# Head attention with score products of 32 rows, two maxima a tile, and the low halves on GpSimd

### Which function is being tuned?

```python
# layer 1 (k = 0 in the kernel)
def _feature_map(x, fm_w, fm_b):
    z = jnp.einsum('nshd,ed->nshe', x, fm_w) + fm_b
    return jnp.concatenate([jnp.exp(z), jnp.exp(-z)], axis=-1)
v, k, q = (_feature_map(x, fm_w, fm_b) for x in (v, k, q))
scores = jnp.einsum('nqhd,nkhd->nhqk', q, k) / jnp.sqrt(jnp.float32(EMBED))
attn = jax.nn.softmax(scores, axis=-1)
out = jnp.einsum('nhql,nlhd->nqhd', attn, v)
# layer 2 (k = 1)
scores = jnp.einsum('bqhd,bkhd->bhqk', Q, K) / jnp.sqrt(jnp.float32(HEAD_DIM))
attn = jax.nn.softmax(scores, axis=-1)
out = jnp.einsum('bhqk,bkhd->bqhd', attn, V).reshape(B, Sd, E)
```

### Which lines change?

The block-diagonal keys become compact: each band of 32 rows holds its own heads only, two for each half of the features in the first attention and four in the second. Eight products a tile, each on 32 rows and 154 columns, replace four (first attention) or three (second) on 128 rows. Bands 0 and 1 are issued alternately to banks 5 and 6, then TensorE waits for them and issues band 3 to the same two banks, then band 2 to bank 7. VectorE takes one maximum and one subtraction over banks 5 and 6 (12 heads) and one over bank 7 (4 heads). ScalarE writes the f16 high half of chunks 0 to 3 and an f32 copy of all ten chunks; GpSimd casts chunks 4 to 9 to f16 and makes all three low halves.

```diff
-        kblk1 = sb("kblk1", [P, B, HEADS, CTX])
+        kblk1 = sb("kblk1", [P, B, 2, 2, CTX])
-        kblk2 = sb("kblk2", [P, B, HEADS, CTX])
+        kblk2 = sb("kblk2", [P, B, QUAD, CTX])
# GpSimd
-                    for j, (c0, c1) in ((1, (4, 8)), (2, (8, CHUNKS))):
-                        pool.wait_ge(sem("prF"), 2 * i + j)
-                        if j == 1 and t >= 2:
+                    for j, (c0, c1) in enumerate(((0, 4), (4, 8), (8, CHUNKS))):
+                        pool.wait_ge(sem("prF"), 3 * i + j + 1)
+                        if j == 0 and t >= 2:
                             pool.wait_ge(sem("pv_ps"), i - 1)
+                        if j:
+                            link(pool.tensor_copy(prT[:, t % 2, 0, c0 * P:c1 * P], prF[:, c0 * P:c1 * P]))
                         pool.tensor_tensor(prT[:, t % 2, 1, c0 * P:c1 * P], prF[:, c0 * P:c1 * P],
                                            prT[:, t % 2, 0, c0 * P:c1 * P], ALU.subtract)\
...
# TensorE: scores(t)
-                    for j, (h0, h1) in enumerate(BANK_HEADS):
...
+                    def band(r, ps, at_ps, part):
+                        at_r = slice(ROWS * r, ROWS * r + ROWS)
+                        keys = kb[at_r, b, part, :, :] if k == 0 else kb[at_r, b, 2 * part:2 * part + 2, :]
+                        return mm(bank[ps][:, at_ps * n:at_ps * n + n], qf[at_r, b, part if k == 0 else 0, q], keys)
+
+                    if t:
+                        pe.wait_ge(sem("sh"), 2 * (NT * k + t - 1) + 1)
+                    for part in range(2):
+                        lower = band(0, 5, part, part)
+                        upper = band(1, 6, part, part)
+                    lower.then_inc(sem("bands"), 1)
+                    upper.then_inc(sem("bands"), 1)
+                    pe.wait_ge(sem("bands"), 2 * (NT * k + t + 1))
+                    band(3, 5, 2, 0)
+                    band(3, 6, 2, 1).then_inc(sem("sc_ps"), 1)
+                    if t:
+                        pe.wait_ge(sem("sh"), 2 * (NT * k + t - 1) + 2)
+                    band(2, 7, 0, 0)
+                    band(2, 7, 1, 1).then_inc(sem("sc_ps"), 1)
# ScalarE: turned(t, j)
-                    act.activation(prT[:, t % 2, 0, c0 * P:c1 * P], bank[2 + j][:, 0:(c1 - c0) * P], ACT.Copy)\
-                        .then_inc(sem("prT"), 1)
-                    if j:
-                        if t:
-                            act.wait_ge(sem("prT_lo_pool"), 2 * (i - 1) + j)
...
+                    if j == 0:
+                        act.activation(prT[:, t % 2, 0, c0 * P:c1 * P], src, ACT.Copy)
+                    if t:
+                        act.wait_ge(sem("prT_lo"), 3 * (i - 1) + j + 1)
+                    act.activation(prF[:, c0 * P:c1 * P], src, ACT.Copy).then_inc(sem("prF"), 1)
# VectorE: shift(t)
+                    for j in range(2):
+                        dve.wait_ge(sem("sc_ps"), 2 * i + j + 1)
+                        nb, nh = (2, 6) if j == 0 else (1, QUAD)
+                        s_ps = psum[:, 5 + 2 * j:5 + 2 * j + nb, 0:nh * CTX].rearrange("p b (h k) -> p b h k", k=CTX)
+                        h = slice(12 * j, 12 * j + nb * nh)
+                        top_of = mx[:, t % 2, h].rearrange("p (b h) -> p b h", b=nb)
+                        link(dve.tensor_reduce(top_of, s_ps, AX.X, ALU.max))
...
-                def low(t):
...
-                    tt(prT[:, t % 2, 1, 0:4 * P], bank[2][:, :], prT[:, t % 2, 0, 0:4 * P], ALU.subtract)\
-                        .then_inc(sem("prT_lo"), 1)
```

More of the change, by code:

```diff
@@ L23 @@
 SPAN = 3
-BANK_HEADS = ((0, 6), (6, 11), (11, 16))
+ROWS = 32
+QUAD = 4
 E1, F1 = 8, 512
@@ L58 @@
     "pack_b": [("w1T", 4 * D), ("w2T", 4 * D), ("b1", 4)],
-    "pack_c": [("mask8", HEADS), ("mask16", 8), ("fm", HD), ("fmb", 1), ("sign", 1), ("fcT", 2 * D),
+    "pack_c": [("mask8", HEADS), ("mask_pair", 2), ("mask_quad", 4), ("fm", HD), ("fmb", 1), ("sign", 1), ("fcT", 2 * D),
                ("vmask", CHUNKS * SPAN), ("r1T", E1), ("Wk", D), ("Wv", D)],
@@ L66 @@
 LAYOUTS = {name: layout(parts) for name, parts in PACKS.items()}
-ROWS = [("gx", 4), ("gf", 4), ("ob", D), ("b2", D), ("fmb_row", D), ("fcb", D), ("r1b", E1), ("bo", D),
+ROW_PARTS = [("gx", 4), ("gf", 4), ("ob", D), ("b2", D), ("fmb_row", D), ("fcb", D), ("r1b", E1), ("bo", D),
         ("gamma", D), ("beta", D), ("db", D)]
-ROW_AT, ROW_LEN = layout(ROWS)
+ROW_AT, ROW_LEN = layout(ROW_PARTS)
 def build(nc, x_in, packs, rows_in, gate1, up1, down1, gate2, up2, down2, sel_in, token_rows, result_rows,
@@ L123, in build @@
         yT = sb("yT", [P, B, S])
-        bank = [ctx.enter_context(nc.psum_tensor(f"bank{i}", [P, 512], F32)) for i in range(8)]
+        psum = ctx.enter_context(nc.psum_tensor("psum", [P, 8, 512], F32))
+        bank = [psum[:, i, :] for i in range(8)]
         arena = sb("arena", [P, 9728])
@@ L401, in head_att @@
                     i = NT * k + t
-                    for j, (c0, c1) in ((1, (4, 8)), (2, (8, CHUNKS))):
-                        pool.wait_ge(sem("prF"), 2 * i + j)
-                        if j == 1 and t >= 2:
+                    for j, (c0, c1) in enumerate(((0, 4), (4, 8), (8, CHUNKS))):
+                        pool.wait_ge(sem("prF"), 3 * i + j + 1)
+                        if j == 0 and t >= 2:
                             pool.wait_ge(sem("pv_ps"), i - 1)
+                        if j:
+                            link(pool.tensor_copy(prT[:, t % 2, 0, c0 * P:c1 * P], prF[:, c0 * P:c1 * P]))
                         pool.tensor_tensor(prT[:, t % 2, 1, c0 * P:c1 * P], prF[:, c0 * P:c1 * P],
                                            prT[:, t % 2, 0, c0 * P:c1 * P], ALU.subtract)\
-                            .then_inc(sem("prT_lo_pool"), 1)
+                            .then_inc(sem("prT_lo"), 1)
             def halves(v, vs, ready, n):
@@ L457, in _ @@
                 for b in range(B):
-                    pool.tensor_tensor(kblk1[:, b, 8 * g:8 * g + 8, :], along(kf[:, g, b * CTX:(b + 1) * CTX], 8),
-                                       over(w("mask16"), CTX), ALU.mult).then_inc(sem("kblk"), 1)
+                    pool.tensor_tensor(kblk1[:, b, g, :, :], along(kf[:, g, b * CTX:(b + 1) * CTX], 2),
+                                       over(w("mask_pair"), CTX), ALU.mult).then_inc(sem("kblk"), 1)
             pool.wait_ge(sem("k2"), 1)
             for b in range(B):
-                pool.tensor_tensor(kblk2[:, b, :, :], along(k2T[:, b * CTX:(b + 1) * CTX], HEADS),
-                                   over(w("mask8"), CTX), ALU.mult).then_inc(sem("kblk"), 1)
+                pool.tensor_tensor(kblk2[:, b, :, :], along(k2T[:, b * CTX:(b + 1) * CTX], QUAD),
+                                   over(w("mask_quad"), CTX), ALU.mult).then_inc(sem("kblk"), 1)
             norm(2)
@@ L508, in norm_T @@
                     if l in (3, 5):
-                        pe.wait_ge(sem("sh"), 3 * NT * (l // 2))
+                        pe.wait_ge(sem("sh"), 2 * NT * (l // 2))
                     for t in range(TPB):
@@ L656, in scores @@
                         pe.wait_ge(sem("qf"), 2 * (b + 1) if k == 0 else 2 * B + b + 1)
-                    for j, (h0, h1) in enumerate(BANK_HEADS):
-                        i = 3 * (NT * k + t) + j
-                        if t:
[L660 to L669, removed]
+                    q = slice((t % TPB) * P, (t % TPB) * P + P)
+                    n = QUAD * CTX // 2
+                    def band(r, ps, at_ps, part):
[16 more added lines that the diff above has]
+                    band(2, 7, 1, 1).then_inc(sem("sc_ps"), 1)
                 def turned(t):
@@ L675, in turned @@
                         if t:
[L676 to L679, removed]
+                            pe.wait_ge(sem("prF"), 3 * (i - 1) + j + 1)
                         for c in range(c0, c1):
@@ L689, in products @@
                     for c in range(CHUNKS):
[L690 to L693, removed]
+                        if c % 4 == 0:
+                            pe.wait_ge(sem("prT_lo"), 3 * i + c // 4 + 1)
                         h = first_head(c)
@@ L751, in logits @@
                 pe.wait_ge(sem("yT"), B * (3 + 2 * k) + b + 1)
-                pe.wait_ge(sem("prT_lo"), NT * (k + 1))
-                pe.wait_ge(sem("prF"), 2 * NT * (k + 1))
+                pe.wait_ge(sem("prF"), 3 * NT * (k + 1))
                 for t in range(TPB):
@@ L1083, in probs @@
                         act.wait_ge(sem("pr_pad"), 1)
[L1084 to L1087, removed]
+                    act.wait_ge(sem("sh"), 2 * i + 1 + j // 2)
+                    pairs = sh[:, 0:12, :].rearrange("p (b u h) k -> p b u (h k)", b=2, u=3)
+                    here = pr[:, t % 2, 0:KEYS]
+                    n = QUAD * CTX
+                    if k == 0:
+                        heads = here.rearrange("p (g r x) -> p r g x", g=2, r=4)
+                        heads = (heads[:, 0:2, :, :], heads[:, 3, :, :], heads[:, 2, :, :])[j]
```

(33 more changed lines are left out.)

### What does the profiler show before the change?

The page is one execution under the profiler, slowest core; times in us unless marked ns, Lnnn a source line. Parts: engine busy times, 40 slices in busy tenths (PEclk is TensorE's granted clock), DMA queues, the critical chain, the costliest instruction groups (busy, mean ns, idle before and its releaser), DMA issues.

```text
span 398.9 us, 6473 instructions
## 1 busy us (share of the span) xinstructions
PE 290.0 (73%) x2117; PEld 223.0 (56%) x2117; DVE 239.7 (60%) x746; ACT 150.7 (38%) x343; POOL 157.7 (40%) x183
## 2 busy tenths in 40 slices
PE   4969589997651999999917899662698933774533
PEld 3544336886540899999813577652376632552213
DVE  3573756997575154563366999675133217458876
ACT  2425217887212223232311688621254410410361
POOL 2349331333403377756314134420567532503102
PEclk9996859998855799999965999865699985555556
DMA  8980000000112677776230000010212210000001
GB/s 271 427 356 2 0 0 2 2 2 1 54 53 84 208 221 242 231 246 211 76 112 0 2 2 1 2 47 8 39 34 54 49 55 25 0 2 1 0 0 53
DMA packets 17988, 31.64 MB, mean 79 GB/s; under 512 B 2402, under 2 KB 9572, under 8 KB 17316
## 3 DMA queue, kind: packets, MB, share of 16 engines
q1 hardware_dynamic: 15524, 26.24, 19.4%
q0 software_dynamic: 2432, 4.99, 4.6%
HBM read 26.63 MB, written 4.59 MB: 78 GB/s over the span
## 4 chain that ended last, share of the span: by engine, by line
PE 43%; DVE 30%; issue 9%; DMA 6%; POOL 6%; ACT 4%; SPq 0%; DVEq 0%; POOLq 0%; ACTq 0%
PE bank L494 36%; DVE arena L1254 6%; DVE mx L1360 5%; PE bank L512 3%; DMA arena<-token_rows,row_from 3%; DVE stats L1265 3%; POOL result_rows L442 2%; POOL arena L427 2%; ACT yT L1003 1%; DVE y L1274 1%; DMA x<-x_in 1%; POOL rstd L375 1%; PE bank L681 1%; DVE hmx L1728 1%; DMA arena<-result_rows 1%
## 5 line engine op out<-in xcount | busy, mean ns | idle before, releaser
L1254 DVE TENSOR_TENSOR arena<-arena,bank 128x512 f32<-128x512 f32 (+1 forms) x38 | 23.6, 620 | 56.3 <-PE bank L494 55.4
L406 POOL TENSOR_TENSOR arena<-arena 128x512 f16<-128x512 f32 (+1 forms) x32 | 28.6, 915 | 61.2 <-ACT arena L1101 61.2
L427 POOL DMA_INDIRECT arena<-token_rows,row_from x38 | 37.0, 974 | 38.7 <-DVE row_from L1494 27.8
L442 POOL DMA_INDIRECT result_rows<-arena,row_to x38 | 37.5, 987 | 34.8 <-DVE arena L1522 29.4
L512 PE MATMUL bank<-pack_a_sb,y 128*128 128x128 f32 x64 | 17.1, 409 | 37.9 <-DVE y L1274 35.8
L494 PE MATMUL bank<-kblk,arena 128*128 128x385 f32 (+3 forms) x112 | 41.7, 517 | 1.6 <-ACT arena L1070 0.9
L1152 ACT ACTIVATE arena<-bank 128x512 f32<-128x512 f32 (+1 forms) x38 | 20.7, 544 | 47.8 <-PE bank L494 47.8
L494 PE MATMUL bank<-d_sb,arena 128*128 (+1 forms) x274 | 37.2, 276 | 1.8 <-DVE arena L1522 1.8
L1003 ACT ACTIVATE yT<-bank 128x512 f32<-128x512 f32 x16 | 9.6, 598 | 69.6 <-PE bank L512 69.6
L512 PEld LDWEIGHTS bank<-pack_a_sb,y 128*128 128x128 f32 x64 | 11.0, 180 | 43.7 <-issue 37.3
L494 PEld LDWEIGHTS bank<-d_sb,arena 128*128 128x128 f32 (+1 forms) x274 | 33.6, 192 | 2.7 <-issue 2.7
(11 more groups left out here) (270 smaller groups left out, 604.4 us busy)
## 6 DMA issues: line engine op xcount, KB each, us to landing
g_ring<-gate SPq DMA_DIRECT2D x23, 256.0 KB
u_ring<-up SPq DMA_DIRECT2D x23, 256.0 KB
d_sb<-down SPq DMA_DIRECT2D x1, 2048.0 KB, 14.4
d_sb<-down SPq DMA_DIRECT2D x1, 1536.0 KB, 23.0
token_rows<-y SPq DMA_DIRECT2D x6, 256.0 KB, 2.2
g_sb<-gate SPq DMA_DIRECT2D x1, 1408.0 KB, 17.1
u_sb<-up SPq DMA_DIRECT2D x1, 1408.0 KB, 19.8
pack_d_sb<-pack_d SPq DMA_DIRECT2D x1, 1175.0 KB, 10.0
```

The lines of the kernel that those rows point to most:

```text
L406: pool.tensor_tensor(prT[:, t % 2, 1, c0 * P:c1 * P], prF[:, c0 * P:c1 * P], prT[:, t % 2, 0, c0 * P:c1 * P], ALU.subtract)\
L427: pool.indirect_dma_start(xsl[:, s % XR, :], None, token_rows[k], row_of(row_from, s))\
L442: pool.indirect_dma_start(result_rows[k], row_of(row_to, s), ysl[:, s % YR, :], None)\
L1254: return dve.tensor_tensor(o, a, b, op)
```

### How fast was the old version?

| | |
|---|---|
| median of 3 runs | 402.32 us (400.63 to 403.01) |
| profiled execution: own time / span | 400.68 us / 398.9 us |
| granted TensorE clock, mean of the span | 0.793 |
| busy: PE, DVE, ACT, POOL | 290.0, 239.7, 150.7, 157.7 us |
| chain that ended last | PE 43%, DVE 30%, issue 9%, DMA 6%, POOL 6%, ACT 4% |
| maximum of 5 heads, 385 elements (L1360) | 0.55 us |
| maximum of 6 heads, 462 elements (L1360) | 0.63 us |
| subtraction of 385 and of 462 elements | 0.56 and 0.64 us |
| stretch 82.14 to 91.95, two tiles: PE, DVE, ACT, POOL busy | 9.81, 9.50, 7.70, 3.77 us of 9.81 |

### What did the forecast say?

The prediction took GpSimd's 4.1 to 4.2 us a tile as the limit, with a period of 4.25 us in both attentions. Sum: 402.3 - 3.9 - 0.6 + 3.0 - 0.3, about 400.5 us, range 395.5 to 406.5.

### What happened to the run time?

Change in run time: +3.4%.

The changed kernel takes 415.59 us (median of 4 runs, 411.98 to 417.58) where the kernel before takes 401.65 us in runs on the same chip; the ratio is 1.0335, with a 95% interval of 1.0242 to 1.0427. It is 13.9 us slower. Its four executions fall into two pairs: 411.98 and 413.70 us with a granted TensorE clock of 0.781 and 0.779 over the span, 417.48 and 417.58 us with 0.755 and 0.750.

The account below looks back on a forecast made before the run.

Parts of the forecast that it names:

- Products on different groups of 32 rows overlap and save 0.6 us of TensorE's time a tile: TensorE's scores in both head attentions: 2.32 us shrinks through overlap, saving 0.6 us, to about 4.2 us a tile.
- VectorE's work 3.9 us and GpSimd's 4.1 to 4.2 us a tile: Head attentions: VectorE loses 0.68 and 0.3 us, to about 3.9; GpSimd gains a subtraction and two casts, from 1.78 us.
- the new limit: GpSimd's 4.1 to 4.2 us a tile sets the pace in both head attentions, with an expected period of 4.25 us.
- a gain of 4.5 us over fourteen steps: Seven periods in each head attention give back 3.9 us in the first and 0.6 us in the second.
- ScalarE is never the last: Head attentions: ScalarE loses two copies, gains one, and never sets the pace; no size given.
- The second attention's period before, taken as 4.34 us: Second head attention, kernel before: scores of successive tiles start 4.34 us apart (234.20 to 238.54).
- The last tile waits for the whole GpSimd series: End of each head attention: GpSimd's 4.1 us series ends 1.5 us later, a cost of 3.0 us for both.
- The first scores may come 0.3 us earlier: Before the attentions: compact keys shorten GpSimd's preparation, so the first scores may start 0.3 us earlier.
- The way named as the strongest to a slower kernel: GpSimd takes 4.7 us a tile, ScalarE stalls behind it: first attention gains 0.8, second loses 2.5, ends lose 4; 408 us.

### Why was the prediction wrong?

The prediction was 400.5 us, in a range of 395.5 to 406.5; the kernel took 415.6. The runs named here are each set beside the kernel before on their own chip, where it took 399.8 to 400.0 us in place of 401.65.

**The main cause: GpSimd's longer series was placed behind a wide subtraction, through ScalarE's program order.** ScalarE's program has the first exponential of a tile before the copies of the tile before it. The change makes that exponential wait for a maximum and a subtraction over 924 elements, 1.12 us each, where it waited for 462, about 0.64 each. The copies then start 2.8 us after the transposes that they read (78.67 for 75.86; before, 84.03 for 82.61), GpSimd's three subtractions and two casts, 4.05 us in place of 1.8, start behind the copies, and the products with the values wait for them before the next scores. That loop takes 10.21 us for two tiles, 5.1 a tile, while VectorE has 4.03 us of work a tile, ScalarE 3.66, GpSimd 4.05, and TensorE does a tile in 4.30 where nothing holds it. Two runs open it at two different places: with ScalarE's copies ahead of the exponential, and nothing else moved, the changed kernel takes 405.2 us; with one maximum and one subtraction a bank, and the first exponential cut by bank, 405.1 us. Each gives back 8.5 or 8.6 of the 13.9 us. It needs both parts of the change: GpSimd's part alone on the kernel before takes 401.0 us (ratio 1.0047), the wide operations alone 405.4 us, both with products of 128 rows 414.2 us. 1.2 and 5.6 us apart make 14.2 together. Inside the two attentions alone it is plainer still: GpSimd's part shortens them by 1.3 us, the wide operations lengthen them by 0.8, both together by 8.3, and the whole change by 9.7. The Trainium skill, page "TensorE: Matmul & The Clock Gate", lists ScalarE and VectorE as strict first-in, first-out in the table at its head. The trace agrees: ScalarE stood idle for 1.60 us ahead of the exponential, and the copy behind it did not pass it.

Step by step:

- **Products on different groups of 32 rows overlap and save 0.6 us of TensorE's time a tile: right.** From the start of the scores to the next transposes TensorE takes 1.62 us (84.17 to 85.79) in place of 2.25 (84.93 to 87.18), with a pause of 0.33 us in its weight loads between the two sets of bands. But it is worth nothing in this kernel: with products of 128 rows put back it took 414.2 us, as far above the kernel before.
- **VectorE's work 3.9 us and GpSimd's 4.1 to 4.2 us a tile: right.** VectorE is busy 32.21 us for eight tiles, 4.03 each; GpSimd's series is 4.05.
- **GpSimd's 4.1 to 4.2 us as "the new limit", a period of 4.25 us in both attentions: this step failed.** It took the largest sum of one engine's work for the period, and put the waits between the engines at next to nothing. From first to sixth normalisation the tiles are 5.02 and 5.18 us apart, where before they were 4.80 and 4.74. Forecast was a gain of 4.5 us over fourteen steps; there was a loss of 3.3 over those ten. Once either place of the loop is opened, the period is 4.5 us in the first attention and 4.6 in the second, nearer to the forecast.
- **"ScalarE is never the last": this is where the loop was missed.** By its load that is so (29.3 us of 50.3), but its order passes VectorE's delay on to GpSimd.
- **The second attention's period before, taken as 4.34 us: mis-sized.** It was one interval; the mean of five steps is 4.74.
- **The last tile waits for the whole GpSimd series, 1.5 us later in each attention: right in mechanism, small in size.** The last two tiles take 1.98 and 1.94 us longer. With GpSimd's part alone they take 0.53 and 1.45 longer; with the copies put first, 0.36 and 1.15. So half of it or more comes with the late start of the series.
- **"The first scores may come 0.3 us earlier": of no use.** They start 0.09 us earlier. But the first maximum starts 2.88 us behind them in place of 1.92, since it now needs three of the four bands; so it comes 0.87 us later, and filling the pipeline costs another 1.31 and 1.21 us.
- **The way named as the strongest to a slower kernel had the right place and too small a size:** a stall around GpSimd, 408 us. It put the time into GpSimd's work being longer; the work was as forecast, and the wait ahead of it was longer.

The granted clock falls in the changed kernel, from 0.94 and 0.92 to 0.88 and 0.81 over the attentions, that is, more of them at 1.2 in place of 2.4 GHz. It is not the main cause: with products of 128 rows the clock was 0.95 and 0.92 and the time as far above the kernel before, and the five steps of the first attention took 25.11 us for 24.00 at a clock of 1.00 in both kernels. It may have a part: while the pipelines fill, the clock is 0.73 and 0.67 where it was 0.91 and 0.86, and between the two pairs of executions of the changed kernel, at 0.78 and 0.75 over the span, lie 4.7 us. No run here sets the clock apart. The Trainium skill, page "Perfetto Trace Analysis", section "Identifying the Most-Contended Engine", says to optimise the engine of highest occupancy first, and its section "Optimization Strategy" to look for the gaps and the semaphore behind each. Here the trace bears out the second more than the first: VectorE's busy time fell from 38.05 to 32.21 us in the first attention, and that attention became 4.40 us longer, since the idle time ahead of ScalarE's first exponential grew from 0.34 to 1.60 us.

What stays open: with row products and wide operations but the low halves shared as before, the kernel takes 413.0 us, and only 410.2 with the copies first. The wait that explains the changed kernel is thus not enough for that mixture. Without the row products it takes 405.4 us, so they cost 7.6 us there, though they cost nothing in the changed kernel; filling its first pipeline takes 17.79 us at a clock of 0.50, for 13.99 us at 0.97 with products of 128 rows. Whether the clock is the cause was not isolated. Nor was it explained why the part between the two attentions grows by 2.4 us. And with the loop opened the kernel is still 5 us over the one before: in the run without wide operations the last two tiles of the attentions take 8.2 and 8.1 us for 7.5 and 6.8, and the part between 2.25 us more, 4.3 us in all, of which faster steady tiles give 2.3 back.

### What carries over to other kernels?

Sum each engine's work for a bound, then close every loop: start at one instruction, follow what it releases, through every engine's program order, back to the same instruction some tiles later, and divide by the tiles. An operation made wider saves its fixed part once and delays everything that was waiting for its first half, also what merely stands behind that in some engine's order. Two parts of a change that each cost little (1.2 and 5.6 us) can cost 14 when they lie on the same loop; before undoing either, try the order of the engine between them; here that gave back 8.5 of 13.9 us, and the kernel stayed slower than the one before.

### What did the runs show of the hardware?

- Products on different groups of 32 rows overlap, as their span shows: 16 instructions of 32 x 154, all f32, span 1.69 us, where the 8 of 128 rows span 2.32 for the same 1,232 columns, both at a granted clock of 1.00.
- GpSimd's f32 to f16 cast cost 0.61 us for 512 and 0.40 us for 256 elements a partition beside a busy VectorE, and its subtractions stayed at 1.16 and 0.67 us when it had twice the work (1,157 ns before, 1,159 after).
- A maximum of 924 elements out of two PSUM banks took 1.12 us, and 308 elements 0.47: 0.65 us for 616 more, so about 0.15 us of each is fixed, an estimate from those two.
